# Loop order of the diagonal blocks in the second convolution

**Profile.** One profiled execution on the slowest core, in us unless ns is written; L12 is line 12 of the kernel. 1 busy time (PEld: TensorE's weight loads), 2 busy tenths in 40 slices (PEclk: granted clock), 3 DMA queues, 4 the chain that ended last, 5 costly groups with the idle time before them and its releaser, 6 DMA issues.

```text
span 503.5 us, 19239 instructions
## 1 busy us (share of the span) xinstructions
PE 380.3 (76%) x8578; PEld 216.3 (43%) x8578; DVE 302.8 (60%) x449; ACT 223.1 (44%) x488; POOL 129.1 (26%) x111
## 2 busy tenths in 40 slices
PE   2046787686877788798876887878788787996995
PEld 0013545454554554443532443434343344543662
DVE  3963357768967779878577566865667661204400
ACT  2105644546546454343543565564645654142221
POOL 7942144352445414635402002020020000000000
PEclk9999988899989978867987899999999998898555
DMA  7373462455635536233143234334342101000225
GB/s 211 114 135 115 109 181 65 101 162 114 176 72 121 164 87 184 64 82 107 35 90 84 79 90 129 69 87 130 92 129 67 37 15 42 0 1 0 49 56 181
DMA packets 90350, 48.15 MB, mean 96 GB/s; under 512 B 66396, under 2 KB 88124, under 8 KB 90268
## 3 DMA queue, kind: packets, MB, share of 16 engines
q1 hardware_dynamic: 89980, 46.63, 36.1%
q10 hardware_dynamic: 288, 0.30, 0.2%
HBM read 28.02 MB, written 17.69 MB: 91 GB/s over the span
## 4 chain that ended last, share of the span: by engine, by line
PE 45%; DVE 22%; issue 9%; ACT 8%; SPq 6%; DMA 5%; POOL 4%; ACTq 0%; POOLq 0%
PE ps L547 10%; DVE mx L1065 9%; PE ps L583 9%; PE ps L739 7%; ACT prob L833 6%; PE ps L463 4%; PE ps L604 4%; SPq L365 3%; PE ps L705 3%; DVE rden L1088 3%; SPq L382 2%; PE ps L713 2%; PE ps L529 2%; DMA right<-mt 2%; PE ps L496 2%
## 5 line engine op out<-in xcount | busy, mean ns | idle before, releaser
L1065 DVE TENSOR_REDUCE mx<-ps 128x8 f32<-128x512 f32 (+1 forms) x216 | 140.3, 686 | 112.2 <-PE ps L547 111.3
L547 PE MATMUL ps<-right,left 126*32 126x256 bf16 (+3 forms) x1728 | 148.4, 343 | 57.9 <-ACT prob L833 17.5
L833 ACT ACTIVATE prob<-ps 128x512 f32<-128x512 f32 x216 | 125.1, 596 | 108.7 <-PE ps L547 105.3
L547 PEld LDWEIGHTS ps<-right,left 126*32 126x32 bf16 (+3 forms) x1728 | 56.5, 106 | 131.1 <-ACT prob L833 39.9
L583 PE MATMUL ps<-prob,vmz 128*24 128x32 f32 (+1 forms) x4608 | 72.8, 216 | 21.3 <-ACT prob L833 12.6
L583 PEld LDWEIGHTS ps<-prob,vmz 128*24 128x24 f32 x4608 | 62.5, 108 | 41.8 <-issue 20.0
L463 PE MATMUL ps<-xband,w_in_sb 96*32 96x192 f32 (+1 forms) x480 | 38.0, 431 | 11.2 <-DMA bn_sb<-in_bn 7.1
L934 POOL TENSOR_TENSOR parts<-yq,ones 128x384 bf16<-128x384 f32 x12 | 13.5, 1123 | 125.8 <-ACT yq L754 119.0
L911 POOL TENSOR_TENSOR e<-yq 128x1536 f32<-128x1536 f32 x6 | 19.7, 3290 | 71.9 <-ACT yq L754 71.9
L796 ACT ACTIVATE vmz<-ps 32x128 f32<-32x128 f32 (+1 forms) x108 | 32.5, 301 | 10.5 <-POOL vmz L896 9.6
L1088 DVE RECIPROCAL rden<-ps 128x384 f32<-128x384 f32 x12 | 30.6, 2548 | 10.9 <-PE ps L604 10.9
(11 more groups left out here) (88 smaller groups left out, 344.4 us busy)
## 6 DMA issues: line engine op xcount, KB each, us to landing
xband<-in_xw SPq DMA_DIRECT2D x12, 624.0 KB, 5.2
left<-left_d SPq DMA_DIRECT2D x36, 192.0 KB
right<-right_d SPq DMA_DIRECT2D x288, 24.0 KB
xband<-in_xw SPq DMA_DIRECT2D x6, 702.0 KB, 5.7
left_d<-parts SPq DMA_DIRECT2D x12, 288.0 KB
right_d<-parts SPq DMA_DIRECT2D x12, 288.0 KB
left_d<-parts SPq DMA_DIRECT2D x12, 192.0 KB
right_d<-parts SPq DMA_DIRECT2D x12, 192.0 KB
```

Of the source, the lines that this page charges most:

```text
L547: mm = pe.matmul(ps[n * w:n * w + n, bank, t * HEADS * n:(t + 1) * HEADS * n], left[wp][0:rows, b, n * w:n * w + n], right_view(f, wp)[0:r ...
L833: act.activation(prob[:, step, :], ps[:, T_BANK + step % 2, :], ACT.Exp).then_inc(s.exp_done, 1)
L1065: dve.tensor_reduce(mx[:, step * BANK // n:(step + 1) * BANK // n], ps[:, S_BANK + step % 2, :].rearrange("p (x n) -> p x n", n=n), AX.X, ...
```

**Timings so far.**

| what | value |
|---|---|
| median of 3 runs | 505.44 us |
| profiled execution, its own time | 505.29 us |
| its span | 503.5 us |
| mean granted TensorE clock | 0.891 |
| TensorE busy | 380.3 us (76%) |
| VectorE busy | 302.8 us (60%) |
| ScalarE busy | 223.1 us (44%) |
| matmuls of L739 (x512) | 35.1 us busy, 462.2 to 497.4 us of the span |

**Computes.**

```
wt  = relu(norm(mean(x) @ w1.T)) @ w2.T + b2         # per image and channel, 3x3
wt *= MASK                                           # keeps taps (0,0) (0,1) (0,2) (1,0)
out = depthwise_conv(x, wt, padding=1) + bias        # x: 8*48 = 384 rows of 48x48
```

**Change tried.** The loop over the row groups g moves from the outside to the inside: g, tap, q becomes tap, q, g. The count for ScalarE is given at the last tap's last column block, once for each g.

```diff
-                for g in range(4):
-                    for a, (dr, dc) in enumerate(TAP_AT):
-                        for q in range(4):
-                            r = (4 * d + q) * CELL_ROWS + dr
+                for a, (dr, dc) in enumerate(TAP_AT):
+                    for q in range(4):
+                        r = (4 * d + q) * CELL_ROWS + dr
+                        for g in range(4):
                             pr = slice(32 * g, 32 * g + 32)
                             mm = pe.matmul(ps[32 * q:32 * q + 32, 4 * (i % 2) + g, 0:CELL], diag_w[pr, t - 1, a, :],
                                            x1[t][pr, r:r + CELL_ROWS, dc:dc + WD], start=(a == 0), stop=(a == TAPS - 1),
                                            skip_group_check=True)
-                    mm.then_inc(conv_psum, 1)
+                            if (a, q) == (TAPS - 1, 3):
+                                mm.then_inc(conv_psum, 1)
```

**After the run.** Faster: a run takes 3.9% less time than it did.

The changed kernel took 484.92 us (median; 484.17 to 486.79) beside 504.47 us for the kernel before on the same chip: ratio 0.9608, 95% interval 0.9553 to 0.9662. The forecast was 489 us, within 482 to 498.

A forecast was written before the change was run, and what follows sets the result against it. The last convolution's matmuls were taken as the bound: from a measured 35 us to 15.4 to 16.6 at sixteen tiles a step (about 21 at twelve), with 1.5 us given back to evictions; forecast 489 us, within 482 to 498.

The forecast's parts named there:

- That the matmuls are the critical path, and how far they reach: Second convolution at the end: matmuls bound 35.14 us of the chain's last 64; the queue ahead reaches two of four row groups.
- Sixteen tiles a step, 16.6 us with steps of 0.52 us: Second convolution, row groups innermost: 512 matmuls take 32 steps, 15.4 us at 0.48 or 16.6 at 0.52; about 21 with twelve tiles.
- Bunched evictions, 1.5 us: End of a half image: its four banks finish together, so the last eviction follows four of 0.50 us, 1.5 us later.
- Stores keep up: Stores of the last stage: at about 330 GB/s a half image of 0.59 MB needs 1.8 us out of some 4.
- Row groups of one column block share a way to PSUM, eight a step is the limit, 507 us: Rival for the last stage's matmuls: a shared way to PSUM limits them to eight a step, kernel 507 us; chance not given.

**Why the prediction came out right in its number, and where it missed.**

**Main cause.** The 18.7 us that the last stage lost come from two effects of having all four row groups at work together: the matmuls use sixteen of the 32x32 tiles instead of four to eight, and TensorE's granted clock rises from 0.5 to 1.0 about 4.4 us into the stage, where it used to stay at 0.5 for all of it. From the first matmul to the last evictions the stage took 35.2 us before and 15.4 after. Either effect alone is worth most of that, so neither can be called the larger one. The clock alone was measured: with the old loop order kept and only the clock brought to 1.0 ahead of the stage (a single run), these 35.2 us fell to 18.9 and the kernel took 485.4 us; the tiles then bring another 4.1 us, as the new order entered at 1.0 took 14.8. The tiles alone can only be estimated, since the new order raises the clock by itself. While the clock was still 0.5, 125 matmuls began in the first 4.2 us, a pace by which 512 take 17.2 us, and the first of four half images took 4.8 us, which makes 19.2 for four. So the tiles alone would bring 35.2 us to some 17 to 19 (an estimate), and the clock the rest.

**That the matmuls are the critical path, and how far they reach: right.** The forecast read from the weight loads that four, then eight tiles were at work, since TensorE gets at a second row group while the first still runs but not at all four. With the row groups in the middle loop (tap, row group, column block) the kernel took 482.4 us, ratio 0.967, so being innermost is not what pays. With the column blocks outermost the weight loads showed four, then twelve, then eight a step again: 32 instructions on four tiles, whichever four they are, narrow the work in the same way.

**Sixteen tiles a step, 16.6 us with steps of 0.52 us: the part that missed.** The stage measured 15.4 us to the last evictions, but not in the way that was forecast; that the figures are close is in part luck. Sixteen tiles at 0.5 did show, but in the first half image only: 4.8 us from its first matmul to its evictions (459.81 to 464.60), against 8.4 us with eight tiles at 0.5 (459.06 to 467.50, where two row groups did the work of four). At that clock the whole stage would have taken 17 to 19 us by the estimate above, a little over the 16.6. Then the clock rose, and the later half images were not held by the array alone: TensorE ran 128 matmuls in 3.06 us and then stood 0.96 us for instructions. What the clock gave beyond the forecast, the pauses and a pace under sixteen a step took back in part.

**At a clock of 1.0 the sixteen tiles gave less than the count of steps says.** Half of the forecast's 16.6 us would be 8.3 us (an estimate), but even with 1.0 from the first matmul the stage needed 14.8 us. A run of 128 matmuls took 3.01 us without a pause, 23.5 ns each. A step of 0.48 us at 0.5 would be 0.24 us at 1.0 (an estimate by the clock), so about ten tiles' worth, not sixteen, got through (0.24 / 0.0235 = 10.2); what holds the pace there these runs do not tell. And the instructions for 128 matmuls, a fetch of 16 KB, came only every 4.0 us. With all stores held back the cycle was 3.5 us (one cycle of one profile, against 4.0 to 4.3 us in four cycles with stores) and the pause 0.41 us instead of 0.96, so the fetches limit by themselves and the stores make it worse. Between the two pauses of the kernel after stand 128 matmuls, 128 weight loads and one such packet (at 472.11 us). In the old order, where a half image took 8.3 us, four packets of the instruction queue came during the matmuls and TensorE never stood idle (35.1 us busy without a break); in the new one, where the 128 matmuls of a half image take 3 us, it did.

**Bunched evictions, 1.5 us: about right.** Four evictions now end the stage in 1.65 us instead of one in 0.50, so 1.15 us. **Stores keep up: right, with a smaller margin.** From the end of the evictions to the end of the span it was 5.5 us instead of 5.6. The forecast's 330 GB/s is an estimate from 211 GB/s at a DMA share of 0.64. The kernel after moved 283 GB/s at a share of 0.80 there, but beside the matmuls only 208 GB/s at 0.86 (467.1 to 472.9 us, 1.2 MB, two half images), so a half image took 2.9 us, not 1.8, out of some 4.

**"Row groups of one column block share a way to PSUM, eight a step is the limit, 507 us": fell.** Thirty-two weight blocks, two for each of sixteen tiles, were loaded at the first step, and the first half image was done in 4.8 us with the clock at 0.5 for all but the last 0.4 us of it.

**The clock was the term left out of the sum.** The forecast's steps of 0.48 to 0.52 us are those of the 0.5 in the earlier trace rows, and its sum had no others. The array did fill and the clock did rise, but the number of tiles is not what decides it: with at most eight tiles the clock rose when they were made of four row groups and two column blocks (matmuls 20.9 us to the last evictions, kernel 490.7 us, ratio 0.980), and it stayed at 0.5 when they were made of two row groups and four column blocks (31.5 us, 500.7 us, ratio 0.997). Why the row groups count for it and the column blocks do not, these runs do not tell; that two row groups still hold a clock of 1.0 (for 18.85 us), to which they did not raise it from 0.5, is shown by a single profile.

**What to carry to other kernels.**

Where small matmuls are packed in tiles, order the loops so that all tiles come up close together (here all sixteen within 32 matmul instructions, two for each); whether the row groups or the column blocks are innermost made no difference that showed (ratios of 0.961 and 0.967, intervals overlapping). Read the granted clock of a stage together with the idle time ahead of it: here five matmuls in the gaps ahead of the stage brought most of the gain with no loop touched (485.4 us beside 500.5 for the kernel before, a ratio of 0.970 in a single run, against 0.961 for the change), and on top of the change they brought nothing that showed (0.960). When two changes each cure most of the same loss, try them in both orders before calling one the larger. When matmuls get short, look for idle "issue" time that returns, as here every 256 instructions (0.76 and 0.96 us). Stores that ran meanwhile lengthened it (0.96 us beside 0.41, one pause each), but holding all of them back was no cure here: from first matmul to end of span the stage then took 30.8 us instead of 22.6.

**What the runs showed that was not expected.**

- The granted clock stayed at 0.5 for the whole 35 us of a stage in which TensorE was never idle, two row groups being at work; the same matmuls held 1.0 for 19 us when they began at 1.0 (one profile).
- TensorE starts matmuls of a later row group before those of an earlier one are through: with 32 instructions a row group, the steps rise to eight tiles when only 20 of the first row group's 32 weight loads are done (8, 4, 4 and 4, in 1.9 us).
- Instruction fetches became a limit: 3.5 us a block of 256 instructions with DMA engines that carry nothing else (one cycle), 4.0 to 4.3 us among the stores, against 3.0 us that TensorE needs for them at a clock of 1.0.
